# Gram products of channels 128 to 191: one 128x128 product of a pair of coefficients, or two 64-column products on the two column halves of the array

**Profiler page.** The page is one execution under the profiler, slowest core; times in us unless marked ns, Lnnn a source line. Parts: engine busy times, 40 slices in busy tenths (PEclk is TensorE's granted clock), DMA queues, the critical chain, the costliest instruction groups (busy, mean ns, idle before and its releaser), DMA issues. The chain is left out here.

```text
span 697.1 us, 15475 instructions; the slowest of 8 cores (688.3 to 697.1 us)
## 1 busy us (share of the span) xinstructions
PE 592.6 (85%) x6385; PEld 528.4 (76%) x6385; DVE 450.9 (65%) x980; ACT 377.9 (54%) x685; POOL 114.0 (16%) x100
## 2 busy tenths in 40 slices
PE   3198979998999989999988997998994995897863
PEld 3197979998999989999986886778971871782730
DVE  0276858986787867878896977971893175077070
ACT  4684564955839467593504701675564454554534
POOL 0140601506023050513371000000000000000000
PEclk9599999999899999999997998999998999898897
DMA  8679992799918997369667533008998999999326
GB/s 246 237 211 292 261 291 101 243 287 253 305 27 284 265 274 243 102 228 280 167 154 148 145 94 86 1 1 179 184 164 310 198 163 316 219 182 289 157 92 271
DMA packets 191726, 138.60 MB, mean 199 GB/s; under 512 B 167444, under 2 KB 172328, under 8 KB 191400
## 3 DMA queue, kind: packets, MB, share of 16 engines
q1 hardware_dynamic: 190520, 135.92, 74.8%
q10 hardware_dynamic: 1136, 1.68, 0.7%
HBM read 62.04 MB, written 50.38 MB: 161 GB/s over the span
## 5 line engine op out<-in xcount | busy, mean ns | idle before, releaser
L441 PE MATMUL ps<-region,big 128*128 128x128 f32 x1392 | 167.6, 285 | 14.9 <-DVE high_low L584 11.2
L441 PEld LDWEIGHTS ps<-region,big 128*128 128x128 f32 x1392 | 165.5, 200 | 15.9 <-issue 15.6
L1126 DVE STREAM_TRANSPOSE big<-big 128x1024 f32<-128x1024 f32 x48 | 102.3, 2253 | 102.3 <-ACT big L790 102.3
L916 PE MATMUL ps<-region,high_low 128*128 128x192 f16 x1280 | 114.1, 254 | 16.6 <-ACT wts L801 14.7
L916 PEld LDWEIGHTS ps<-region,high_low 128*128 128x128 f16 x1280 | 111.3, 102 | 21.6 <-issue 18.3
L343 ACT ACTIVATE region<-big 128x1024 f16<-128x1024 f32 x96 | 100.5, 1047 | 24.1 <-DMA big<-x_gram 23.9
L494 PE MATMUL ps<-region,high_low 128*128 128x64 f16 x512 | 98.6, 193 | 0.1
L630 DVE SCALAR_TENSOR_TENSOR region<-ps,tscale,region 128x512 f32<-128x512 f32 x119 | 86.9, 747 | 16.9 <-PE ps L501 16.2
L790 ACT COPY big<-ps 128x384 f32<-128x384 f32 x128 | 61.4, 479 | 60.5 <-PE ps L916 60.5
L935 PE MATMUL ps<-big,inv_sb 32*64 32x512 f32 x768 | 59.4, 683 | 18.9 <-ACT big L801 14.1
L366 ACT ACTIVATE big<-ps 128x504 f16<-128x504 f32 x88 | 50.0, 589 | 24.9 <-PE ps L441 23.8
(11 more groups left out here) (198 smaller groups left out, 875.4 us busy)
## 6 DMA issues: line engine op xcount, KB each, us to landing
big<-x_gram SPq DMA_DIRECT2D x96, 512.0 KB, 6.8
kept<-high_low SPq DMA_DIRECT2D x8, 3072.0 KB, 20.0
out<-big SPq DMA_DIRECT2D x24, 512.0 KB, 3.8
out<-wts SPq DMA_DIRECT2D x24, 512.0 KB, 4.6
big<-by_frequency SPq DMA_DIRECT2D x1, 3264.0 KB, 16.6
big<-by_frequency SPq DMA_DIRECT2D x3, 768.0 KB, 4.8
big<-by_frequency SPq DMA_DIRECT2D x2, 816.0 KB, 15.4
big<-by_frequency SPq DMA_DIRECT2D x6, 192.0 KB, 5.4
```

What stands on the lines that cost most here:

```text
L441: mm = pe.matmul(psD[b % 4][:, P * q:P * (q + 1)], xring[:, i % XRING, 4 * (b % 2) + q, :], fwd_sb[:] if b < unscaled(t) else fwd_scale[:, ...
L916: mm = pe.matmul(dst, hl[:, s, x, :], W[:, k, w, :], start=(w == 0 and s > 0), stop=(w == WTILES - 1))
L1126: dve.transpose(v, v).then_inc(turned, 1)
```

**Timings so far.**

| What | Before |
|---|---|
| median of 3 runs | 695.24 us (692.33 to 695.84) |
| the profiled execution: its own time | 698.99 us |
| its span, slowest core (8 cores) | 697.1 us (688.3 to 697.1) |
| TensorE matmul / weight load busy | 592.6 us (85%) / 528.4 us (76%) |
| VectorE / ScalarE / GpSimd busy | 450.9 / 377.9 / 114.0 us |
| L500 and L501, Gram stage, 60 to 420 us | 251 of each, 42.3 us busy each |
| L493, L494, L495, same window | 501 of each, 104.3 + 96.5 + 104.3 us busy |

**Reference program.**

```python
def layer(x, w_proj, fft_filter):
    y = einsum('oc,bchw->bohw', w_proj, group_norm(x, groups=32, eps=1e-5))
    f = rfft2(patches_8x8(y))
    return x + unpatch(irfft2(f * fft_filter, s=(8, 8)))
x = layer(x, L0_conv_w_proj, L0_conv_fft_filter)
x = layer(x, L1_conv_w_proj, L1_conv_fft_filter)
```

**Modification.** The pair of L500 and L501 becomes four products. Each takes the 64 weight columns of one coefficient against 64 columns of the same coefficient, and writes a 64x64 block on the diagonal: coefficient s in PSUM partitions 0 to 63 (the left column half of the array), s + 1 in partitions 64 to 127. The blocks off the diagonal are set to zero once at the start by VectorE, and TensorE waits for that.

```diff
+                pe.wait_ge(blank_done, 1)
                 transform(0, range(UNSCALED))
...
                         for s in firsts:
-                            two = half_b[:, s:s + 2, :].rearrange("p s c -> p (s c)")
-                            pe.matmul(to[:, cols_bb], two, two, start=(s == firsts[0]), stop=False)
-                            mm = pe.matmul(to[:, cols_bb], two, low[:, s:s + 2, CA:CH], start=False,
-                                           stop=(s == firsts[-1]))
+                            for i in range(2):
+                                dst = to[CB * i:CB * i + CB, 2 * CH + CB * i:2 * CH + CB * i + CB]
+                                pe.matmul(dst, half_b[:, s + i, :], half_b[:, s + i, :], start=(s == firsts[0]), stop=False)
+                            for i in range(2):
+                                dst = to[CB * i:CB * i + CB, 2 * CH + CB * i:2 * CH + CB * i + CB]
+                                mm = pe.matmul(dst, half_b[:, s + i, :], low[:, s + i, CA:CH], start=False, stop=(s == firsts[-1]))
                         mm.then_inc(gram_ready, 1)
...
             def _(dve):
+                for i in range(4):
+                    for h in range(2):
+                        ins = dve.memset(psG[i][CB * h:CB * h + CB, 2 * CH + CB * (1 - h):2 * CH + CB * (2 - h)], 0.0)
+                ins.then_inc(blank_done, 1)
```

**Predicted.** TensorE was taken to bound the Gram stage. An entry's 0.22 us becomes 0.49 us, 0.27 us more in 136 entries, 36 us; waits absorb about 11 us, leaving 25 us: 719 us, between 699 and 740 us.

**After the run.** Slower: a run takes 1.1% more time than it did.

| | Before | After |
|---|---|---|
| median, us | 695.24 (692.33 to 696.68, 5 runs) | 703.18 (699.50 to 773.64, 5 runs) |
| ratio, 95% interval | | 1.0108 (1.0069 to 1.0147) |
| traced execution, own time / span, us | 698.99 / 697.1 | 699.50 / 697.7 |
| TensorE matmul / weight load busy, us | 592.6 / 528.4 | 609.6 / 527.8 |

The change made the kernel slower by 1.1%, 7.5 us. The two traced executions have nearly the same span, because that of before was one of its longer ones and that of after the shortest of its kernel; so they are compared stage by stage, not by their ends.

A forecast was written before the change was run, and what follows sets the result against it.

The forecast's parts named there:

- What bounds the stage: Gram stage: TensorE runs without a gap and is the bound, while VectorE waits 0.25 us for it in each entry.
- The main cause: Gram entries: the array changes tile shape and back in every entry, emptying each time; about 0.10 us seen in the matrix stage.
- The step that failed: Gram entry: eight small products, twice as many as before, at 30 ns each, 0.24 us.
- the case on the other side: Gram sequence: shape changes without emptying, halves stream together; 0.11 us an entry saved, about 7 us, 688 us; faster 0.07.
- The term for both changes of shape: Gram entry: switching to the column halves and back in f16 was estimated at 0.25 us together.
- What the waits hide: Odd tiles: engines wait about 4 us for an input chunk behind the store; three such waits absorb about 11 us.
- its own rule: Odd tiles: the chunk's landing is fixed by the store's start, ahead of the even tile's Gram sequence; waits about 4 us.
- the shared streaming: Gram pair products: both column halves streaming together, nothing else added, would halve 0.22 us an entry, saving about 28 us.
- The memsets: Kernel start: the zeroing lies under the first load; no time was added for it.

**Why the direction was predicted right and the size was not.**

The prediction said 719 us, 24 us slower; measured were 703.18 us, 7.5 us slower by the ratio of 1.0108. It lay in the range of 699 to 740 us, but the forecast change was three times too large.

**What bounds the stage: right.** TensorE sets the pace of an entry, and VectorE waits for it. When the products of channels 128 to 191 took 0.12 us longer, the entries came 1.13 us apart and not 1.00 us, VectorE's wait in front of an entry grew from 0.25 to 0.38 us, and undisturbed tiles of 17 entries went from 38.6 to 40.9 us. All that the change added in TensorE lay on the path, but for the waits below.

**The main cause, the time that TensorE loses at each change of its tile shape: right, and shown.** The prediction took the array to empty there, and read it from the matrix stage of the kernel before, where a 64-column load started 0.10 us behind the end of the wide products in front of it. In the Gram sequence the gap is 0.09 us on the way in and 0.10 us on the way back. The Trainium skill says in "TensorEngine Tiling (Array Packing)", section "Tiling Modes", that a change of tiling mode, unlike a change of tile, drains TensorE. The traces agree: the gaps of 0.09 and 0.10 us stand where the tile shape changes, and between products on the two column halves there is none of that length. Two runs isolate it. With eight products of 64 columns on all 128 weight columns, as many products and loads as in the change but no change of shape, the kernel took 698.33 us, 1.0033 of before. With just one of an entry's products put on the column halves, it took 707.28 us, 1.0113 of before, and an entry was 0.20 us longer, more than with the whole change (0.12 to 0.13 us). The doubled number of instructions is not the cause.

**The step that failed: 0.24 us for the eight small products, at 30 ns each.** They take 0.15 us. The 30 ns were the distance of a 64-column product on the full array, and the run with eight of those shows 29 ns each. On two column halves a pair starts every 0.03 us, so two products share the time of one. The prediction named this ("if both column halves stream together"), but kept it for the case on the other side and left it out of the sum. The very products from which it read the emptying show the sharing too (kernel before, core 7, timeline of 375.5 to 378.8 us): the four of L854, 192 columns each on column halves, are followed 0.37 us after their start, where four of that size on the full array would take 0.64 us at 160 ns.

```profile
376.67 0.55 PE L854 MATMUL ps<-region,big 128*64 128x192 f32 x4
...
377.04 0.34 PE L857 MATMUL ps<-region,ident_sb 128*64 128x64 f32 x4
```

The term for both changes of shape was too large as well: 0.25 us put down, 0.19 us measured as gaps. (The first pair behind a change is followed only after 0.06 us. Counted with the changes, and all pairs at 0.03 us, they cost 0.22 us, and the run with one product on the halves gives the same: 0.42 us less three wide products and one pair.) Together an entry's block became 0.34 us and not 0.49 us, where it was 0.22 us: 0.12 to 0.13 us more instead of 0.27 us. In 136 entries that is 16 to 18 us and not 36 us.

**What the waits hide: 11 us predicted and about 10 us measured, but the number is in part luck.** In the kernel before, three tiles wait for an input chunk that is queued behind the 6 MB store of the tile in front. With the stores of three tiles cut to 0.4 MB, the change costs 17.9 us (675.33 to 693.26 us); with whole stores it costs 7.5 us. About 10 us are hidden. The prediction let each wait of about 4 us be used up by a tile that was to grow by more than that. The tiles grew by 2.3 us, so by its own rule (the landing is fixed by the store's start, and one Gram sequence lies between) three waits could take in 6.8 us, and with the right sizes the kernel would have come out 9 to 11 us slower. Of this part the waits for input chunks show 6.3 us: they fell from 11.9 to 5.6 us a core. The other 4 us the prediction did not have. While it waits, TensorE stands idle, and behind the wait its granted clock was 0.50, the lower of its two levels: 12.3 us of that a core in the kernel before, 4.3 us with the change, whose waits are shorter, and none without the change once the stores were small. A tile with a wait thus lost 5 to 7 us before and not 4 us. One experiment corrected a further belief, that a later store would free the chunks: with the second half of it issued six chunks later, the kernel before took 700.24 us (1.0035, 0.9990 to 1.0080), and the wait was in the next tile.

**What it saves: the shared streaming, but too little of it.** Eight small products instead of four wide ones save 0.07 us in an entry (0.15 against 0.22 us), about 9 us over the kernel, and the two changes of shape, 0.19 us, cost 26 us. **The memsets** at the start took 1.34 us and were over at 2.2 us, before the first products began at 7.6 us on the same core: no cost, as predicted.

**What to carry to other kernels.**

Column halves pay only where many products of that shape stand together: here a round trip between shapes cost 0.19 us and each pair of small products gave back about 0.02 us, so some ten pairs must follow one another before anything is gained, an estimate from these two numbers. When a stage is bound by TensorE but waits now and then for data, find what the wait is tied to: a cost in front of it is seen in full only once it is larger than the wait. Look at the granted clock behind such a wait too: here it was about a third of what the waits cost (6 of 17.5 us, by estimate). And a bound on what two things cost together should be worked out with both effects in, the one that helps as well as the one that hurts.

**What the runs showed of the hardware.**

- At a change of tile shape no f16 product starts for 0.09 us (into the halves) and 0.10 us (back; 0.12 us in the run with one product on the halves, with 0.03 us for its pair), much as the 0.10 us seen for f32 in the matrix stage. The weight load for the new shape does not start before it is over (150.31 us, at the same time as its matmul).
- Products of 64 columns with loads of 128 weight columns kept a pace of 29 ns over eight in a row; the loads of 64 columns on two halves kept 30 ns for two products. The load of 64 weight columns is recorded with 0.11 to 0.12 us, no shorter than the 98 ns of a load of 128 columns, and that did not limit the pace of either.
- With stores and input chunks in one queue, moving 3 of 6 MB back by six chunks moved a loss of about 7 us whole from one tile to the next (38.62 to 45.59 us, and 45.12 to 38.24 us on core 7); the sum of the two steps stayed there (83.7 and 83.8 us) and grew by 2 us as a mean of the cores.
- Behind an idle time of 3.75 us of TensorE in the transforms, its granted clock was 0.50 (176 to 180 us, core 7, kernel before), and 21 transform products took 4 us; at 1.00, in front of the wait, 49 took 5.6 us.
